# Nine products without a reader taken out of a decoder kernel's first stage

### What does this kernel compute?

```python
def _L0_attn_ref(x, wq, bq, wk, bk, wv, bv, wo, bo):
    q = x @ wq + bq
    k = x @ wk + bk
    v = x @ wv + bv
    w = jnp.einsum('bqh,bkh->bqk', q, k) * (1.0 / math.sqrt(64))
    w = w + jnp.triu(jnp.ones((1, 112, 112)), 1) * -1e11
    w = jax.nn.softmax(w, axis=-1)
    return jnp.einsum('bqk,bkh->bqh', w, v) @ wo + bo
...
x = x + _L0_attn_ref(_layernorm(x), ...)
x = x + _L0_xattn_ref(_layernorm(x), ctx_1024, ...)
x = x + _L0_ffn_ref(_layernorm(x), ...)
x = x + _L1_attn_ref(_layernorm(x), ...)
x = x + _L1_xattn_ref(_layernorm(x), ctx_1024, ...)
x = x + _L1_ffn_ref(_layernorm(x), ...)
```

### What was edited?

The function `spare` and its three calls are removed: two products behind the last group's turned ones, two behind the weighted ones, five behind the output ones. Nothing else is touched.

```diff
@@ -453,11 +453,6 @@
                                      p1z[:, j * T:(j + 1) * T], a_wo[:], start=True, stop=True)
                 last.then_inc(s("a_out"), 1)
 
-            def spare(n):
-
-                for i in range(n):
-                    pe.matmul(PS[0:96, i % 2, 0:NK * T], ident[:, 0:96], xnT[:, i % 2, 0:NK * T], start=True, stop=True)
-
             inputs(0)
             pe.wait_ge(s("ld_qkv"), 16 * 5)
             pe.wait_ge(s("consts"), 5)
@@ -468,19 +463,14 @@
                     turned(g - 1)
                 if ours(g):
                     scores(g)
-                else:
-                    spare(2)
                 if ours(g - 1):
                     weighted(g - 1)
-                if not ours(g):
-                    spare(2)
                 if ours(g + 1):
                     inputs(g + 1)
                 if ours(g - 1):
                     if g == 1:
                         pe.wait_ge(s("ld_a"), 16 * 4)
                     output(g - 1)
-            spare(5)
```

### What did one profiled run look like?

One profiled execution on the slowest core, in us unless ns is written; L12 is line 12 of the kernel. 1 busy time (PEld: TensorE's weight loads), 2 busy tenths in 40 slices (PEclk: granted clock), 3 DMA queues, 4 the chain that ended last, 5 costly groups with the idle time before them and its releaser, 6 DMA issues.

```text
span 1117.5 us, 30331 instructions
## 1 busy us (share of the span) xinstructions
PE 1061.7 (95%) x12222; PEld 754.6 (68%) x12222; DVE 694.4 (62%) x1714; ACT 569.3 (51%) x1031; POOL 437.3 (39%) x362
## 2 busy tenths in 40 slices
PE   4989999999999999899999999989999999989998
PEld 2556777777777777676656666666666666656665
DVE  5456666666666666437657777744555555578887
ACT  2454566656566665532234555546666666632221
POOL 5579999999999995111000000001111111000000
PEclk9999999999999999999999999999999999999999
DMA  7413122121212202100000000001000002000000
GB/s 206 136 71 105 53 91 91 52 89 64 90 60 80 89 14 79 35 12 1 1 1 2 2 0 0 1 15 30 28 27 27 16 25 71 19 5 1 24 15 29
DMA packets 25968, 49.04 MB, mean 44 GB/s; under 512 B 8775, under 2 KB 17668, under 8 KB 23348
## 3 DMA queue, kind: packets, MB, share of 16 engines
q1 hardware_dynamic: 22868, 27.02, 8.2%
q0 software_dynamic: 3040, 21.17, 5.2%
HBM read 44.51 MB, written 1.84 MB: 41 GB/s over the span
## 4 chain that ended last, share of the span: by engine, by line
PE 78%; DVE 15%; ACT 3%; issue 2%; DMA 1%; SPq 0%; ACTq 0%; POOL 0%; POOLq 0%; DVEq 0%
PE PS L573 8%; PE PS L566 5%; PE PO L590 5%; PE PS L1490 4%; PE PT L604 4%; PE PO L1507 4%; PE PO L986 3%; PE PT L1528 3%; PE PS L964 3%; PE PT L622 3%; PE PO L1547 3%; PE PT L1240 2%; PE PO L1541 2%; DVE prob L814 2%; PE PO L596 2%
## 5 line engine op out<-in xcount | busy, mean ns | idle before, releaser
L814 DVE TENSOR_REDUCE prob<-PS 112x2 f32<-112x224 f32 (+1 forms) x256 | 158.5, 662 | 101.6 <-PE PS L573 94.3
L736 ACT ACTIVATE big<-PS 125x896 f32<-125x896 f32 x128 | 117.7, 919 | 117.8 <-PE PS L573 117.8
L566 PE MATMUL PS<-big,qm 32*112 32x487 f32 x512 | 137.3, 611 | 10.8 <-DVE prob L814 6.7
L573 PE MATMUL PS<-qm,big 32*125 32x112 f32 (+1 forms) x2048 | 140.9, 276 | 0.4 <-issue 0.4
L573 PEld LDWEIGHTS PS<-qm,big 32*125 32x125 f32 (+1 forms) x2048 | 118.4, 180 | 1.8 <-issue 1.7
L229 POOL TENSOR_TENSOR tick_g<-tick_g 1x1 f32<-1x1 f32 x36 | 6.7, 187 | 263.3 <-PE PO L1303 144.9
L1710 POOL TENSOR_TENSOR qm<-qT,pmask 128x224 f32<-128x224 f32 x32 | 17.9, 560 | 223.0 <-DVE qT L1376 223.0
L1622 ACT ACTIVATE big<-PS 125x1792 f32<-125x1792 f32 x48 | 79.5, 1657 | 29.1 <-PE PS L1490 29.1
L566 PEld LDWEIGHTS PS<-big,qm 32*112 32x112 f32 x512 | 35.5, 169 | 49.7 <-issue 33.4
L2010 POOL TENSOR_TENSOR m_raw<-f_up,f_down 128x1024 f32<-128x1024 f32 x20 | 59.2, 3004 | 6.0 <-DVE PO L324 6.0
L2010 POOL TENSOR_TENSOR m_raw<-m_raw,f_coef 128x1024 f32<-128x1024 f32 x20 | 60.1, 3003 | 0.0
(11 more groups left out here) (337 smaller groups left out, 2524.4 us busy)
## 6 DMA issues: line engine op xcount, KB each, us to landing
ctxT<-in_ctx SPq DMA_DIRECT2D x32, 375.0 KB, 3.0
f_down<-in_L_ffn_up_weights POOLq DMA_DIRECT2D x5, 1024.0 KB, 5.0
f_coef<-in_L_ffn_up_weights POOLq DMA_DIRECT2D x5, 1024.0 KB, 5.1
f_down<-in_L_ffn_down_weights POOLq DMA_DIRECT2D x5, 1024.0 KB, 5.0
f_coef<-in_L_ffn_down_weights POOLq DMA_DIRECT2D x5, 1024.0 KB, 5.1
f_up<-in_L_ffn_W_exp SPq DMA_DIRECT2D x1, 1024.0 KB, 6.5
f_turned<-in_L_ffn_W_con SPq DMA_DIRECT2D x1, 1024.0 KB, 5.3
X<-in_x SPq DMA_DIRECT2D x2, 448.0 KB, 4.3
```

Source lines behind the costliest of these rows:

```text
L566: last = pe.matmul(PS[0:T, g, 0:T + TC], q[rows, m, e, :], k[rows, m, e, :], start=True, stop=True)
L573: last = pe.matmul(PS[0:n, g, t * T:(t + 1) * T], ko[rows, m, e, lo:lo + n], qo[rows, m, e, :], start=True, stop=True)
L736: act.activation(prob2[:, e, g:g + 2, :, :].rearrange("p r c q -> p r (c q)"), PS[0:KT, g:g + 2, 0:NB2 * T], ACT.Exp).then_inc(s("x_probs" ...
L814: last = v.tensor_reduce(nm2[:, m, e, g:g + 2, 16 * (1 - e) + part], PS[0:T, g:g + 2, lo:hi], AX.X, ALU.max, negate=True)
```

### How fast was the old version?

| | |
|---|---|
| median of 3 runs | 1120.93 us (1120.67 to 1121.18) |
| profiled execution, its own time | 1119.33 us |
| span of the profiled execution | 1117.5 us |
| busy: TensorE products / weight loads | 1061.7 us (95%) / 754.6 us (68%) |
| busy: VectorE / ScalarE / GpSimd | 694.4 us (62%) / 569.3 us (51%) / 437.3 us (39%) |
| the chain that ended last | PE 78%, DVE 15%, ACT 3%, issue 2%, DMA 1% |
| mean granted TensorE clock | 0.997 |

### What happened to the run time?

The kernel now needs 1.1% more time.

The changed kernel took 1134.44 us (1132.22 to 1134.5, 3 runs) against 1120.93 us before: ratio 1.0109, 95% interval 1.0073 to 1.0146. The medians lie 13.5 us apart, and the interval lies wholly above 1, so the change made the kernel slower. The profiled execution has a span of 1132.4 us, 14.9 us more than that of before, and a mean granted clock of 0.98 against 0.997.

The account below looks back on a forecast made before the run. Where the change acts, TensorE was taken to wait for ScalarE and VectorE, with the last five products holding up the second stage. 1120.9 - 0.75 = 1120.2 us; it predicted 1120.3 us, range 1119.5 to 1123.2 us.

Parts of the forecast that it names:

- The gain that was forecast: Second stage's first copy of `xnT`: without the last five products about 0.75 of VectorE's 0.83 us free time comes back.
- whether the clock falls: First stage's end, without the nine products: new waits each nearer 2 us, so full clock held for slightly likelier.
- an earlier fall of the clock: Earlier in the kernel, a single 3.33 us wait was followed by clock 0.50; eight projection products took 4.86 us, later 3.22.
- a clearly slower time: Whole kernel: slower by over 0.2%, chance 0.18; within 0.2% got 0.79, faster by over 0.2% got 0.03.
- the prediction's own time for a fall: Strongest way to a slower time: clock falls at the first stage's end, 1120.2 + 3.3 = 1123.5 us.
- two stretches of 1.64 us: Second stage's first products at half clock after a fall: cost put at 2 x 1.64 = 3.3 us.

### Why was the prediction wrong?

**The main cause.** The nine products kept TensorE's clock at its full level over the waits at the first stage's end. Without them TensorE waited 1.42 us, worked 0.95 us, and waited 1.81 us, and in that second wait the granted clock fell to 0.50, at 65.9 us. It stayed there until about 96.6 us, through nearly the whole first round of the second stage, which hangs on TensorE. From the place ahead of the change to the second round the trace grew by 11.6 us. With the nine left in as instructions but cut to 8 columns on either side, the kernel took 1133.56 us, much as without them (1134.44 us), so it was their work and not their place that was lost.

**The gain that was forecast came.** The prediction said that the last five held up the second stage's first copy by about 0.75 us. In the trace before, VectorE's last residual ends at 68.89 us and the copy starts at 70.39 us, 1.50 us later; after, it ends at 72.17 us and the copy starts at 72.99 us, 0.82 us later. So 0.68 us came back: a right term, but small beside the 11.6 us.

**The step that failed: whether the clock falls.** The prediction argued that an earlier fall of the clock had followed a wait of 3.33 us, while the new waits were each nearer 2 us, and held the full clock for the likelier case. Nothing in the trace before said that waits near 2 us are safe at this place; that one of 3.33 us was followed by a fall does not say it. The prediction also looked at the waits ahead of and behind the output products and left out the first of the three, 1.42 us ahead of the weighted ones. The clock fell 1.05 us into a wait of 1.81 us that had this wait and only 0.95 us of work ahead of it. With the first four products put back, it fell in the single wait of 1.90 us that the five used to fill, and the kernel took 1124.19 us. Nor does the length of a wait settle it: a wait of 2.28 us ahead of the sixth stage's first products was followed by full clock in the trace before (2.63 us for eight) and by half clock for part of them in the one after (4.33 us).

The chances did not fit the argument either. Full clock was called only slightly likelier, yet a clearly slower time got 0.18, and the range ended at 1123.2 us, below the prediction's own time for a fall, 1123.5 us.

**The size was off as well.** For the case of a fall the prediction priced two stretches of 1.64 us, 3.3 us, from the products that ran at half clock after the fall near 23 us. That low stretch was about 7 us long: the granted clock was 0.76 from 22 to 24 us and 0.53 from 28 to 30 us, and it came back within eight long projections on 128 rows. The one of the changed kernel was about 31 us long. In it score products on 32 rows alternate with groups on 128, and the clock did not come back although TensorE was busy without a gap from 82 to 95 us. It came back near the end of eight value products on 128 rows, which ran for 3.64 us without a break. With five products on 128 rows and 336 columns put into that round it rose within them, at 86.1 us, and the kernel took 1129.64 us. With the same five on 32 rows it did not, and the kernel took 1135.19 us.

The kind of work behind a fall is not the whole of it. With only the first four of the nine kept, the clock fell near 70.1 us and was back near 77.0 us, just behind the second stage's first products on 128 rows, 4.57 us of them at half clock; in the changed kernel the same 4.57 us of products, at half clock as well, did not bring it back. The two differ in when the clock had fallen: about 2 us ahead of these products there, about 7.5 us ahead of them here. Why that should decide it is not shown. So a fall at this place had no single price: with the low stretch of 7 us the part of the trace around it grew by 1.4 us, with that of 31 us by 11.6 us.

**Levels and busy time.** The Trainium skill, page "TensorE: Matmul & The Clock Gate", section "What's actually happening", states two levels, 1.2 and 2.4 GHz, and a gate that goes by how busy the engine has been recently. The traces agree on the levels (0.50 and 1.00). Busy time by itself is not enough in these runs: with the nine products on 32 rows TensorE was busy from 60 to 78 us without a gap at 0.50. For modelling, the same section of the Trainium skill puts the ramp with which a kernel starts at less than 1% of a typical span. The loss here is of another kind, a fall in mid-kernel, and its place alone cost 11.6 of 1120.9 us, 1.0%.

**What is not the change.** Of the 14.9 us between the two traces, 1.5 us arise ahead of it, in the first stage's start. The third group's projections started at 38.97 us before and at 40.48 us after, and at 38.91 to 40.91 us in the six other kernels, which have the same instructions up to that place. A further 1.7 us are the sixth stage's start, in part at half clock. It ran so (3.88 to 4.33 us for the eight) in five of the eight traces, that of the kernel with the first four kept among them, and at full clock (2.63 us) in three. Whether the change makes it more frequent is not shown. The kernel before also had one run of 1132.6 us and one of 1124.67 us among 21. Their mean granted clocks are 0.985 and 0.991, against 0.995 to 0.997 in the others, so the clock was low for longer in them; where it was low is not known, as they have no trace.

### What carries over to other kernels?

Before taking out work that nobody reads on TensorE, look at the granted clock around it and at what runs next, not only at who waits for it. Do not call a wait safe because it is shorter than one that was followed by a fall: here falls came in waits of 1.81 and 1.90 us, and the same 2.28 us went either way. Look at all waits of a stretch and the work between them, not only at the longest. Give a fall of the clock a range and not one price, since the half clock can last far beyond the wait that caused it: about 7 us in one of these kernels, 31 us in another. Where it lasts long, a few full-height products may be worth more than they cost.

### What did the runs show of the hardware?

- TensorE busy without a gap did not bring the clock back where products on 32 rows stood among the others: at 0.50 from 82 to 95 us in the changed kernel, and from 60 to 78 us with the nine products on 32 rows in their old places (between products on 64 and 112 rows).
- Five products on 128 rows and 336 columns raised it before they ended (at 86.1 us, started at 82.39 us); the same on 32 rows kept TensorE busy from 84.88 to 90.79 us, a score product among them, and did not.
- The same 4.57 us of products on 128 rows, begun at half clock, brought the clock back in one kernel (near 77.0 us, after a fall near 70.1 us) and not in another (73.43 to 78.00 us, after a fall near 65.9 us).
- The same wait ends in a fall in one execution and not in another: the 2.28 us ahead of the sixth stage's first products were followed by full clock in the trace before and by half clock in the trace after.
- With the nine on 32 rows, eight runs spread from 1127.09 to 1141.66 us; with the nine on 128 rows all but two of 21 lay between 1119.1 and 1122.01 us.
